# Splitting the layer-1 tiles straight from PSUM, the expert bias as a weight row, and the gates broadcast by DMA

**Profile.** One profiled execution on the slowest core, in us unless ns is written; L12 is line 12 of the kernel. 1 busy time (PEld: TensorE's weight loads), 2 busy tenths in 40 slices (PEclk: granted clock), 3 DMA queues, 4 the chain that ended last, 5 costly groups with the idle time before them and its releaser, 6 DMA issues. The chain is left out here.

```text
span 360.4 us, 5315 instructions; the slowest of 8 cores (355.4 to 360.4 us)
## 1 busy us (share of the span) xinstructions
PE 332.1 (92%) x1674; PEld 248.7 (69%) x1674; DVE 258.1 (72%) x592; ACT 257.1 (71%) x501; POOL 219.4 (61%) x197
## 2 busy tenths in 40 slices
PE   8689997799999997798999999989999989998995
PEld 6456775577677874466686677657766589887994
DVE  3678599958977885897987876605575238899664
ACT  3638776568678753679958866899889747876772
POOL 5657776773644454822547865788656525786563
PEclk9969999999999999999999999999999969999999
DMA  6714000300000500200200200000000025000000
GB/s 150 202 59 118 0 1 0 105 0 0 2 1 0 118 0 1 59 3 1 60 0 0 61 2 2 0 2 2 0 3 0 0 79 156 2 1 0 16 2 15
DMA packets 12235, 11.01 MB, mean 31 GB/s; under 512 B 1264, under 2 KB 10160, under 8 KB 11952
## 3 DMA queue, kind: packets, MB, share of 16 engines
q1 hardware_dynamic: 11792, 10.51, 11.4%
q10 hardware_dynamic: 416, 0.16, 0.2%
HBM read 8.28 MB, written 0.26 MB: 24 GB/s over the span
## 5 line engine op out<-in xcount | busy, mean ns | idle before, releaser
L423 POOL TENSOR_TENSOR probs_lo<-probs,probs_hi 128x512 fp32r<-128x512 f32 x69 | 88.6, 1297 | 50.9 <-ACT probs_hi L498 29.1
L838 POOL TENSOR_TENSOR h_lo_f<-h_f,h_hi_f 128x512 fp32r<-128x512 f32 (+1 forms) x64 | 70.5, 1101 | 76.9 <-DVE h_hi_f L736 76.9
L476 ACT ACTIVATE h_f<-ps_hf,b 128x512 f32<-128x512 f32 (+1 forms) x128 | 74.0, 582 | 51.1 <-PE ps_hf L862 50.3
L738 DVE TENSOR_TENSOR h_lo_f<-h_f,h_hi_f 128x512 fp32r<-128x512 f32 (+1 forms) x64 | 51.7, 808 | 24.9 <-ACT h_hi_f L476 24.8
L497 ACT ACTIVATE probs<-ps_s 128x512 f32<-128x512 f32 x64 | 38.5, 601 | 16.9 <-PE ps_s L1032 9.1
L498 ACT ACTIVATE probs_hi<-ps_s 128x512 fp32r<-128x512 f32 x64 | 38.4, 600 | 0.0
L476 ACT ACTIVATE h_hi_f<-ps_hf,b 128x512 fp32r<-128x512 f32 (+1 forms) x64 | 36.9, 576 | 0.0
L703 DVE CUSTOM_DVE_ANT_0 ps_i<-ps_i,mask_q 128x512 f32<-128x512 f32 x48 | 33.0, 714 | 4.3 <-PE ps_i L931 3.9
L1050 PE MATMUL ps_v<-probs_hi,v_hi 128*66 128x512 f32 x80 | 33.3, 416 | 0.0
L1028 PE MATMUL ps_s<-q_both,k_twice 128*128 128x512 f32 x80 | 32.1, 401 | 1.2 <-ACT probs_hi L498 1.2
L736 DVE CAST h_hi_f<-h_f 128x512 fp32r<-128x512 f32 (+1 forms) x64 | 29.5, 462 | 4.8 <-ACT h_f L476 4.6
(11 more groups left out here) (271 smaller groups left out, 854.1 us busy)
## 6 DMA issues: line engine op xcount, KB each, us to landing
raw<-in_w SPq DMA_DIRECT2D x24, 256.0 KB, 5.9
q_max<-q_both SPq DMA_DIRECT2D x4, 512.0 KB, 4.7
raw<-in_wq SPq DMA_DIRECT2D x1, 512.0 KB, 5.2
shared<-in_wo SPq DMA_DIRECT2D x1, 512.0 KB, 4.1
x_rows<-in_x SPq DMA_DIRECT2D x1, 256.0 KB, 8.6
raw<-in_wk SPq DMA_DIRECT2D x1, 256.0 KB, 3.0
out_x<-x_rows SPq DMA_DIRECT2D x2, 128.0 KB, 2.2
x_rows<-in_x SPq DMA_DIRECT2D x2, 64.0 KB, 3.1
```

The lines of the kernel that those rows point to most:

```text
L423: ops.tensor_tensor(now.probs_lo[:, n % ATT_LAG, :], now.probs[:, n % ATT_LAG, :], now.probs_hi[:, n % ATT_RING, :].bitcast(F32), ALU.subt ...
L476: last = nc.scalar.activation(out[:, ring(m), 0:width], now.ps_h[m % H_BANKS][:, 0:width], ACT.Relu, bias=b1[:, n:n + 1])
L738: nc.vector.tensor_tensor(now.h_lo[:, ring(m), 0:width], now.h[:, ring(m), 0:width], now.h_hi[:, ring(m), 0:width].bitcast(F32), ALU.subtr ...
L838: nc.gpsimd.tensor_tensor(now.h_lo[:, ring(m), 0:width], now.h[:, ring(m), 0:width], now.h_hi[:, ring(m), 0:width].bitcast(F32), ALU.subtr ...
```

**Timings so far.**

| | before |
|---|---|
| time, median of three runs | 362.39 us |
| profiled execution, its own time | 362.33 us |
| span of its slowest core (core 5) | 360.4 us (cores 355.4 to 360.4 us) |
| granted clock of that core, mean | 0.979 |
| busy: TensorE (PE) | 332.1 us (92%) |
| busy: VectorE (DVE) | 258.1 us (72%) |
| busy: ScalarE (ACT) | 257.1 us (71%) |
| busy: GpSimd (POOL) | 219.4 us (61%) |
| DVE busy in 40 to 63, 84 to 108, 315 to 330, 330 to 345 us | 20.27 of 23, 21.29 of 24, 14.42 of 15, 10.07 of 15 us |
| PE busy in the same stretches | 20.82, 23.56, 13.50, 14.38 us |
| ACT relu tiles (L476), 192 of them | 110.9 us |
| GpSimd lower halves (L838), 64 | 70.5 us, 1.101 us each |
| DVE cast of odd tiles (L736), 256 columns, 300 to 360 us | 0.401 us each |
| gate broadcast matmuls (L991), 32, first to last | 26.2 to 354.9 us |
| DMA, 512 KB load (q_max), issue to landing | 4.7 us |
| DMA, 128 KB store (out_x), issue to landing | 2.2 us |
| chunk 3: gate split (L647, L648) / first gating pass of the chunk (L755) | 329.71 to 330.47 us / 333.33 us |

**Computes.**

```python
x = x + 0.5 * ffn(layernorm(x))
x = x + attention(layernorm(x))        # causal, 16 heads of 64, 4 key/value heads
x = x + 0.5 * ffn(layernorm(x))        # x: (4, 1024, 128) float32

def ffn(xf):                           # 8 experts, 128 -> 512 -> 128
    probs = softmax(xf @ Wr)
    top_v, top_i = top_k(probs, 2)
    gates = top_v / sum(top_v)
    cw = sum(gates[:, :, None] * one_hot(top_i, 8))
    out = 0
    for e in range(8):
        h = relu(xf @ W1[e] + b1[e])
        out += cw[:, e:e + 1] * (h @ W2[e] + b2[e])
    return out
```

**Modification.** The rows of the normalized x sum to zero, so the last feature of x is minus the sum of the others. The new kernel subtracts the last row of W1 (and of the router's Wr) from the other 127, writes 1.0 in the last place of each normalized row, and puts b1 in the last row of W1: the bias comes out of the matmul. The last rows are loaded once more, broadcast to 127 partitions, and GpSimd (VectorE for expert 0) subtracts them. ScalarE now makes one pass for each layer-1 tile, relu into the upper part, and VectorE one, max(psum, 0) - upper, also from PSUM; GpSimd has no part in it. The PSUM bank is freed by VectorE's pass. The gates are stored once per chunk after a 32x32 block transpose on VectorE to a buffer in DRAM and loaded back with a broadcast to all partitions, two experts in one load of 512 columns, or four in one of 256. The 32 broadcast matmuls, their copies and the four gate transposes on TensorE are gone, and the free PSUM bank is a third one for layer-2 sums.

```diff
@@ -42,9 +42,11 @@
 VC = HEAD + 2
 CHUNKS = (TPC, TPC, TPC // 2, TPC // 2)
 HALVES = SEQ // CHUNK
-ROUTE_STEPS = 15
+ROUTE_STEPS = 14
 NORM_TILES = (TPC, TPC, TPC, TPC, CHUNKS[2], CHUNKS[3])
 WARM_UP = 22
+Y_BANKS = 3
+GATE_SLOTS = 4
 STEPS = [(i, g, kt) for i in range(SLOTS_Q) for g in range(KV_HEADS) for kt in range(2 * i + 2)]
 LAST_STEP = {(i, g): n for n, (i, g, kt) in enumerate(STEPS)}
 SCALE = float(HEAD) ** -0.5
...
@@ -106,8 +108,6 @@
                     self.item(*what[1:])
                 else:
                     self.do(*what)
-            if n % FSL == FSL - 1:
-                self.do("spread", c, n // FSL)
             self.do("second", s)
 
     def first_layer(self):
...
@@ -437,10 +444,6 @@
             if x.kind == "xT":
                 width = norm_rows[x.a].shape[1] * P
                 nc.scalar.activation(xT_hi[:, x.a % 2, 0:width], src[:, 0:width], ACT.Copy).then_inc(hi_ready, 1)
-            elif x.kind == "gatesT":
-                width = CHUNKS[x.a] * P
-                nc.scalar.activation(gateT[:, x.a % 2, 0:width], src[0:2 * EXPERTS, 0:width],
-                                     ACT.Copy).then_inc(item_free[x.bank], 1)
             elif x.kind == "K":
                 nc.scalar.activation(now.k_twice[x.a][:, x.b, :], src[:], ACT.Copy).then_inc(hi_ready, 1)
             elif x.kind == "Q":
...
@@ -462,29 +465,23 @@
 
         def act_weights(act, j):
             e = expert(j)
-            act.wait_ge(w1_in_sem[j], 16)
+            act.wait_ge(w1_reduced, j + 1)
             nc.scalar.activation(now.w[e][0][:], now.w1_raw[:, j % RAW, :], ACT.Copy).then_inc(w1_upper, 1)
             act.wait_ge(w2_in_sem[j], 16)
             nc.scalar.activation(now.w[e][2][:], now.w2_raw[:, j % RAW, :], ACT.Copy).then_inc(w2_upper, 1)
 
+        def reduce_w1(engine, ops, j):
+
+            engine.wait_ge(w1_in_sem[j], 32)
+            raw_rows = now.w1_raw[:, j % RAW, :]
+            ops.tensor_tensor(raw_rows, raw_rows, now.w1_last[:, j % RAW, :], ALU.subtract).then_inc(w1_reduced, 1)
+
         def act_relu(act, m):
-            n, width = m % HSTEPS, CHUNKS[m // HSTEPS] * P
+            width = CHUNKS[m // HSTEPS] * P
 
             act.wait_ge(h_done, m + 1)
-
-            for out in (now.h, now.h_hi)[:2 - m % 2]:
-                last = nc.scalar.activation(out[:, ring(m), 0:width], now.ps_h[m % H_BANKS][:, 0:width], ACT.Relu,
-                                            bias=b1[:, n:n + 1])
-            last.then_inc(relu_done, 1)
-
-        def act_gates(act, c, e):
-            E, width = EXPERTS * c + e, CHUNKS[c] * P
-
-            act.wait_ge(spread_done, E + 1)
-            if E >= 2:
-
-                act.wait_ge(gated_ready, E - 1)
-            nc.scalar.activation(now.gate_all[:, e % 2, 0:width], now.ps_g[:, 0:width], ACT.Copy).then_inc(spread_ready, 1)
+            nc.scalar.activation(now.h_hi[:, ring(m), 0:width], now.ps_h[m % H_BANKS][:, 0:width],
+                                 ACT.Relu).then_inc(relu_done, 1)
 
         def act_exp(act, n):
             i, g, kt = STEPS[n]
...
@@ -572,8 +567,11 @@
                 if k >= 1:
 
                     dve.wait_ge(*done("xT", k - 1))
+                wide = P if k in (2, 3) else P - 1
+                if k == 4:
+                    nc.vector.memset(xn[:, some, P - 1:], 1.0)
                 for t in range(T):
-                    nc.vector.tensor_scalar(xn[:, t], rows[:, t, :], moments[:, t, 0:1], rstd[:, t:t + 1], ALU.subtract,
+                    nc.vector.tensor_scalar(xn[:, t, 0:wide], rows[:, t, 0:wide], moments[:, t, 0:1], rstd[:, t:t + 1], ALU.subtract,
                                             ALU.mult).then_inc(xn_ready, 1)
 
         def dve_route(dve, c, stage):
...
@@ -635,22 +633,18 @@
                 nc.vector.reciprocal(inverse[:, some], twice_sum[:, some]).then_inc(routed, 1)
             elif stage == 12:
                 after(13)
-                nc.vector.tensor_tensor(gate[:, some], picked[:, some], over(inverse), ALU.mult).then_inc(routed, 1)
-            elif stage == 13:
+                nc.vector.tensor_tensor(gate[:].rearrange("p e t -> p t e")[:, some], picked[:, some], over(inverse),
+                                        ALU.mult).then_inc(routed, 1)
+            else:
                 after(14)
-                nc.vector.tensor_copy(gate_hi[:, some], gate[:, some]).then_inc(routed, 1)
-            else:
-                after(15)
                 if c >= 1:
 
-                    dve.wait_ge(*done("gatesT", c - 1))
-                nc.vector.tensor_copy(gate_parts[:, some, 0:EXPERTS], gate_hi[:, some].bitcast(F32))
-                nc.vector.tensor_tensor(gate_parts[:, some, EXPERTS:], gate[:, some], gate_hi[:, some].bitcast(F32),
-                                        ALU.subtract).then_inc(gate_ready, 1)
+                    dve.wait_ge(gates_out, 16 * c)
+                nc.vector.transpose(gate_cols[:], gate[:].rearrange("p e t -> p (e t)")).then_inc(gate_ready, 1)
 
         def dve_read(dve, x):
             src, free = now.bank[x.bank], item_free[x.bank]
-            if x.kind in ("gatesT", "maxT"):
+            if x.kind == "maxT":
                 return
             if x in HI:
 
...
@@ -723,6 +717,8 @@
 
         def dve_weights(dve, j):
 
+            if j == 0:
+                reduce_w1(dve, nc.vector, j)
             dve.wait_ge(w1_upper, j + 1)
             e = expert(j)
             nc.vector.tensor_tensor(now.w[e][1][:], now.w1_raw[:, j % RAW, :], now.w[e][0][:].bitcast(F32),
...
@@ -732,17 +728,15 @@
             width = CHUNKS[m // HSTEPS] * P
 
             dve.wait_ge(relu_done, m + 1)
-            if m % 2:
-                nc.vector.tensor_copy(now.h_hi[:, ring(m), 0:width], now.h[:, ring(m), 0:width]).then_inc(hi_odd, 1)
-            else:
-                nc.vector.tensor_tensor(now.h_lo[:, ring(m), 0:width], now.h[:, ring(m), 0:width],
-                                        now.h_hi[:, ring(m), 0:width].bitcast(F32), ALU.subtract).then_inc(lo_even, 1)
+            nc.vector.scalar_tensor_tensor(out=now.h_lo[:, ring(m), 0:width], in0=now.ps_h[m % H_BANKS][:, 0:width], scalar=0.0,
+                                           in1=now.h_hi[:, ring(m), 0:width].bitcast(F32), op0=ALU.max,
+                                           op1=ALU.subtract).then_inc(h_lower, 1)
 
         def dve_gated(dve, c, e):
             E, width = EXPERTS * c + e, CHUNKS[c] * P
 
             dve.wait_ge(h_used, FSL * (E + 1))
-            dve.wait_ge(spread_ready, E + 1)
+            dve.wait_ge(*gate_landed(c, e))
             if e >= 2:
 
                 dve.wait_ge(acc_done, ADDS * c + max(e - 2, 1))
...
@@ -752,8 +746,8 @@
             elif c >= 1:
 
                 dve.wait_ge(*done("lastT", c - 1))
-            nc.vector.scalar_tensor_tensor(out=now.gated[:, e % 2, 0:width], in0=now.ps_y[e % 2][:, 0:width],
-                                           scalar=b2[:, e:e + 1], in1=now.gate_all[:, e % 2, 0:width], op0=ALU.add,
+            nc.vector.scalar_tensor_tensor(out=now.gated[:, e % 2, 0:width], in0=now.ps_y[E % Y_BANKS][:, 0:width],
+                                           scalar=b2[:, e:e + 1], in1=gate_of(c, e), op0=ALU.add,
                                            op1=ALU.mult).then_inc(gated_ready, 1)
 
         def take_values(engine, n):
...
@@ -831,13 +825,8 @@
                     w = now.w[expert(x[0])]
                     nc.gpsimd.tensor_tensor(w[3][:], now.w2_raw[:, x[0] % RAW, :], w[2][:].bitcast(F32),
                                             ALU.subtract).then_inc(w2_lower, 1)
-                elif what == "lower" and x[0] % 2:
-                    m, width = x[0], CHUNKS[x[0] // HSTEPS] * P
-
-                    pool.wait_ge(hi_odd, m // 2 + 1)
-                    nc.gpsimd.tensor_tensor(now.h_lo[:, ring(m), 0:width], now.h[:, ring(m), 0:width],
-                                            now.h_hi[:, ring(m), 0:width].bitcast(F32),
-                                            ALU.subtract).then_inc(lo_odd, 1)
+                    if x[0] + 1 not in (EXPERTS, 2 * EXPERTS - KEPT):
+                        reduce_w1(pool, nc.gpsimd, x[0] + 1)
                 elif what == "second":
                     c, n = divmod(x[0], HSTEPS)
                     if n >= FSL + ADD_LAG and (n - ADD_LAG) % FSL == 0:
...
@@ -974,36 +958,24 @@
                 pe.wait_ge(w1_lower, split_of(c, e) + 1)
             if m >= H_BANKS:
 
-                pe.wait_ge(relu_done, m - H_BANKS + 1)
+                pe.wait_ge(h_lower, m - H_BANKS + 1)
             fs = slice(f * P, (f + 1) * P)
             split_product(pe, now.ps_h[m % H_BANKS][:, 0:width], now.w[e][0][:, fs], now.w[e][1][:, fs],
                           xT_hi[:, slot, 0:width], xT_lo[:, slot, 0:width], x_lower).then_inc(h_done, 1)
-
-        def pe_spread(pe, c, e):
-            E, width = EXPERTS * c + e, CHUNKS[c] * P
-            if e == 0:
-
-                pe.wait_ge(*freed("gatesT", c))
```

(144 more changed lines are left out.)

23 lines of the change are left out of this document (6 added, 17 removed).

**Estimate beforehand.** The prediction took TensorE to set the pace in the expert stages, with VectorE close behind. From 362.4 us it took off 30 us of TensorE time and added back 14, giving about 346 us, range 337 to 354.

**Outcome.** Run time went up by 18.4%.

The changed kernel takes 429.33 us, median of 4 runs (427.64 to 431.04), against 362.57 us for the kernel before on the same chip (362.36 to 362.81): a ratio of 1.184, 95% interval 1.179 to 1.189, so 67 us slower. The profiled execution has a span of 425.5 us on its slowest core (all cores 418.9 to 425.5 us) at a mean granted clock of 0.879.

A forecast was written before the change was run, and what follows sets the result against it.

The forecast's parts named there:

- an extra load and subtraction for expert 0: 1 us: At the kernel's start, an extra load and subtraction for expert 0 were to cost 1 us.
- 30 us of TensorE time removed: In the expert stages, gate broadcasts, GpSimd and like waits, and gate transposes leave TensorE: some 30 us in all.
- 15.7 us for the gate broadcasts: On TensorE, removing 32 gate broadcasts was to save 0.49 us each, 15.7 us in all.
- 8 for GpSimd's lower halves: TensorE's waits for GpSimd's lower halves, 5.2 us, mostly first layer, plus some 3 us of like waits elsewhere: 8 us.
- 6 for the gate transposes: On TensorE, four gate transposes, each with a wait of about 1.2 us and four matmuls: together about 6 us.
- VectorE is close behind: VectorE, now splitting every tile out of PSUM, takes back 7 us in the 256-wide chunk and 3 in the first layer.
- The sum: For the whole kernel: 362.4 - 30 + 14, about 346 us.
- "2 us" for the late gates of the last chunk: Last chunk's gates, ready near 329 us, travel through DRAM until near 336, where they were used near 333: 2 us.
- The way to the other side: VectorE, blocked by late gates and splitting all tiles, stops TensorE for over 30 us; near 368 us, chance of slower 0.05.

**Why the prediction was wrong.**

The prediction was 346 us (337 to 354) with 0.93 for faster; the kernel took 429 us. The main cause of the outcome is one step: the load of W1's last row for each expert, which the prediction mentions only as "an extra load and subtraction for expert 0: 1 us". It writes 127 partitions, and while only such loads were under way the core moved about 25 GB/s at a mean DMA share of 0.07, which is one engine of 16. So 254 KB take some 10 us (254 KB / 25 GB/s, an estimate), twelve times. The prediction did not price this, and its ways to another outcome did not name it. The number that shows it: with that load alone cut into 112 and 15 partitions, the same bytes from the same place, the kernel took 354.4 us instead of 429.3; without that load at all (the last feature's part then left out of the result) it took 345.2. Where the prediction had 1 us, the load cost 84. And the kernel before, with nothing changed but its plain W1 load cut into 127 partitions and 1, went from 361.9 to 421.7 us. With 122 partitions, twice 61, the changed kernel moved 41 to 55 GB/s, at a share of 0.15, while such a load was alone, and took 378.2 us.

The Trainium skill's page "DMA: Bandwidth & Descriptors", section "Why a DMA increments its semaphore by 16 and not by 1", has this as a rule: a transfer uses the largest number of engines up to 16 that divides the size of the outermost dimension on both sides, and it names 127 partitions as a case of one engine. By that rule 122 gives 2 engines, 15 gives 15, and 112 and 128 give 16. The traces agree at 127 (21 to 28 GB/s, share 0.07) and at 122 (41 to 55 GB/s, share 0.15). For 112 and 15 they show a landing in about 6 us; how many engines served those isn't read from them.

How one load became 67 us: at the start two such loads run side by side, so VectorE got expert 0's at 27.2 us, and the first layer-1 matmul moved by 20.9 us. Then SyncE's stream, which issues all weight loads, stood still 6.5 to 8.3 us for each further expert on an issue that took 0.4 to 1.1 us before, and the last expert's weights were cast at 110.6 us instead of 57.3: 20.8 us more in the first layer. The second layer loads four experts anew: 23.3 us more. TensorE, idle in between, was granted 0.69 of its clock in the first 110 us, a mean of stretches at its two levels: from 13 to 23 us, where TensorE did nothing, it was 0.50 (1.2 GHz), and still so from 37 to 45 us, and there matmuls of 512 columns started 0.43 us apart, where in the kernel before, at 1.00 (2.4 GHz), they start 0.23 us apart. There the clock was 0.97 from 17 to 132 us. How much of the loss is waiting and how much the lower clock wasn't separated.

The rest of the steps, judged by the kernel in which nothing of the last-row load is left (345.2 us):

- "30 us of TensorE time removed", of it 15.7 us for the gate broadcasts, 8 for GpSimd's lower halves, 6 for the gate transposes: all three are gone from the trace. The trace of the kernel before allows a check of the sizes. In the 512-wide chunks the matmul before a broadcast and the second one behind it start 1.08 us apart where nothing else waits, with neighbours 0.23 apart: 0.62 us each instead of 0.49, so by estimate 18 us for all 32. TensorE's waits for GpSimd's lower halves sum to 6.8 us. The gate transposes had only two waits in all, 2.2 us, and not four of 1.2, and 12 matmuls, the first four of which took 0.66 us: by estimate 4 us and not 6. So the sum of some 30 us may stand, but by errors that offset each other.
- "VectorE is close behind" and takes back 10 us: not measured by itself. TensorE's waits for the new split sum to 10.1 us without the last-row loads, up to 4.3 of it behind the late gates of the last chunk. The new split is cheaper than assumed, 0.420 us at 256 columns and 0.684 at 512 against 0.475 and 0.745 for the gating pass.
- The sum: without the loads the kernel gained 16.7 us (361.93 to 345.22), where the prediction's terms other than the 1 us for the start give 17. The first layer from its first matmul gained 11.8 us, the second 3.6. That the sum agrees is partly luck, as terms too small and too large offset each other.
- "2 us" for the late gates of the last chunk was too small. VectorE waited for them, first with the last-row load cut into 112 and 15 partitions and then without that load:

```profile
DVE gated_f L749 <- DMA gate_all<-gate_rows: 6.0, 1, 6.0
```
```profile
DVE gated_f L751 <- DMA gate_all<-gate_rows: 5.4, 1, 5.4
```

TensorE waited up to 4.9 and 4.3 us for the tiles behind that. Without the last-row load 2.4 us passed from the end of the gates' transpose (312.0 us) to the issue of their loads and 6.0 us more to the gating pass (320.46 us), where the prediction had 2.2 and 4.7; and it had the gates ready near 329 us, while their split ended at 330.47 us. This is a real cost of the way through DRAM, but it is a wait of some 5 us and not of 67.
- "1 us" for the start was the step that failed. Even with the loads spread it was 4.7 us (15.45 against 10.75 us), and all last-row loads together 9.2 us (354.42 less 345.22).
- The way to the other side was named as VectorE blocked by late gates, near 368 us. A wait of 27.4 us for gates did come, but as a consequence: with the last-row load cut into 112 and 15 partitions and the gates' way unchanged it was under 1 us in the first layer.

Of the 9.2 us that the spread loads still cost, 5.2 us are the start; the rest wasn't taken apart.

**What to carry to other kernels.**

Before a load is priced by another load of the same size, compare their partition counts: a row left out for a neat algebraic reason can turn 16 engines into 1. Write such a load as two whose counts have large divisors up to 16, here 112 and 15. In a profile the sign is a flat low rate (25 GB/s here) at a mean busy share of 0.07 or less, plus issues on the queue that take microseconds instead of 0.4; the waits that an in-order engine shows for something else behind it, as for the gates here, can then be consequences.

**What was not expected of the hardware.**

- A transfer over 127 partitions moved at 21 to 28 GB/s, one over 122 at 41 to 55 GB/s, while loads over 128 partitions reached more than 300 GB/s for the core.
- Such a load also slowed others: a plain 256 KB load took 17.4 us to landing (5.9 before), and an issue on SyncE up to 12.07 us (0.50 before). With the last-row load cut into 122 and 5 partitions the longest of these at the start was 5.38 us.
- VectorE's max-and-subtract out of PSUM took 0.684 us at 512 columns, the add-and-multiply out of PSUM 0.743 us in the same kernel, the changed one without the last-row loads.
